# Transposed attention values, fewer stacked loads and a two-step offset in a fused decoder kernel

## The diff under test

The values' product is turned round: the values (17 columns) are the stationary operand and the exponentials stream, 256 and then 128 columns a head, into one quadrant of 32 rows of a bank for each head. After every two pairs ScalarE copies the bank, TensorE turns it back with two transposes, and VectorE divides. The pairs' queries and keys are laid out in DRAM so that a unit takes three loads. The scan runs from the first step of the loop, the maxima of pairs 0 to 5 are taken two a step behind the first three scans, and the attention of pair s is done at step s + 2; the loop has 34 steps. The rows of the maxima move to another bank and shrink from 96 to 24. The diff, cut to its core:

```diff
-LEAD = 5
+LEAD, OFF = 5, 2
...
 WO_BANKS = (4, 5, 0, 1)
...
-            def split_out(c, n, tile, part):
-
-                sp.dma_start(parts[n].rearrange("(k p) w t -> w p k t", k=KD)[part, :, :, c * 512:c * 512 + 512],
-                             tile[:, :, c * 512:c * 512 + 512]).then_inc(ev("parts%d" % c), 16)
+            def split_out(b, n, tile, part):
+
+                ts = slice(b * S, (b + 1) * S)
+                if n == 0:
+                    sp.dma_start(parts[0][b, :, :, :, part].rearrange("v j d k t -> (v j d) k t"), tile[:, :, ts]
+                                 ).then_inc(ev("parts%d" % (b % 2)), 16)
+                else:
+                    for k in range(KD):
+                        sp.dma_start(parts[1][b, :, :, part, :, k].rearrange("v j d t -> (v j) d t"), tile[:, k, ts]
+                                     ).then_inc(ev("parts%d" % (b % 2)), 16)
 
...
 
                 if v >= 4:
                     sp.wait_ge(ev("st_mm"), 4 * (v - 3))
-                b, us = v // 4, slice(2 * (v % 4), 2 * (v % 4) + 2)
-                q, k = (parts[n].rearrange("(u j d) w t -> j (d w) u t", j=2, d=HD)[:, :, us, b * S:(b + 1) * S]
-                        for n in range(2))
+                elif v >= 2:
+                    sp.wait_ge(ev("s_mm"), 4 * (v - 2) + 1)
+                b, n = v // 4, v % 4
                 for j in range(2):
-                    for rep in range(2):
-                        row = 64 * j + 32 * rep
-                        sp.dma_start(QSR[v % 4][row:row + 32, :, j, :].bitcast(F32), q[j]
-                                     ).then_inc(ev("stack%d" % (v % 2)), 16)
-                        for w in range(2):
-                            sp.dma_start(KSR[v % 4][row + w:row + 32:2, :, :].bitcast(F32), k[j, rep::2]
-                                         ).then_inc(ev("stack%d" % (v % 2)), 16)
+                    sp.dma_start(QSR[v % 4][64 * j:64 * j + 64, j].bitcast(F32),
+                                 parts[0][b, n, j].rearrange("d w u t -> (d w) (u t)").unsqueeze(0).broadcast_to(
+                                     [2, 2 * HD, 2 * S])).then_inc(ev("stack%d" % (v % 2)), 16)
+                sp.dma_start(KSR[v % 4].bitcast(F32), parts[1][b, n].rearrange(
+                    "j r d u t -> (j r d) (u t)").unsqueeze(1).broadcast_to([64, 2, 2 * S])
+                             ).then_inc(ev("stack%d" % (v % 2)), 16)
 
             b_scratch(0)
             b_scratch(1)
@@ -357,26 +365,40 @@
...
+            def parts_out(b):
+                if b % 2 == 0:
+                    sp.wait_ge(ev("hi"), 2 * b + 2)
+                split_out(b, 0, QHI.bitcast(F32), 0)
+                if b % 2 == 0:
+                    sp.wait_ge(ev("lo"), 2 * b + 2)
+                split_out(b, 0, QT, 1)
+                if b % 2 == 0:
+                    sp.wait_ge(ev("hi"), 2 * b + 4)
+                split_out(b, 1, KHI.bitcast(F32), 0)
+                if b % 2 == 0:
+                    sp.wait_ge(ev("lo"), 2 * b + 4)
+                split_out(b, 1, KT, 1)
+
+            parts_out(0)
+            parts_out(1)
+            sp.wait_ge(ev("parts0"), 16 * 6)
+            sp.wait_ge(ev("zero"), 1)
+            stacks(0)
+            stacks(1)
+            parts_out(2)
+            parts_out(3)
+            sp.wait_ge(ev("parts0"), 16 * 12)
+            sp.wait_ge(ev("parts1"), 16 * 12)
+            sp.wait_ge(ev("zero"), 2)
+            sp.wait_ge(ev("dt_sum"), KD)
+            stacks(2)
+            stacks(3)
             for s in range(0, 2 * NS, 2):
                 if s // 2 + 2 < NS:
                     b_row(s // 2 + 2)
-                if s // 2 + 4 < NPAIR // 2:
-                    stacks(s // 2 + 4)
+                v = (s - OFF) // 2 + 4
+                if 4 <= v < NPAIR // 2:
+                    stacks(v)
 
             sp.wait_ge(ev("st_mm"), 2 * NPAIR)
             get("wkv", WKV)
@@ -404,7 +426,7 @@
             get("w2_2", W2[2])
             for name in load:
                 sp.wait_ge(load[name], whole[name])
-            sp.wait_ge(ev("x_final"), 1)
+            sp.wait_ge(ev("own_ready"), 4)
             sp.dma_start(out, XO[:]).then_inc(ev("stored"), 16)
...
 
                 if j == 0:
                     act.wait_ge(ev("mx"), GP * (g + 1))
-                    act.activation(MXR[:, :, :, 0:2 * GP], MX[:].unsqueeze(2).broadcast_to([P, 2, 3, 2 * GP]), ACT.Copy
+                    act.activation(MXR[:], MX[:, g % 2].unsqueeze(2).broadcast_to([P, 2, 3, 2 * GP]), ACT.Copy
                                    ).then_inc(ev("mr"), 1)
                 act.wait_ge(ev("t_mm"), 3 * g + j + 1)
-                act.activation(MR[0:96, g % 2, :], bank[0][0:96, 0:2 * P], ACT.Copy).then_inc(ev("mr"), 1)
-
-            def exponentials(s):
-
-                act.wait_ge(ev("st_mm"), 2 * s + 1)
-                if s >= 2:
-                    act.wait_ge(ev("o_mm"), s - 1)
-                act.activation(PX[:, s % 2, 0:2 * S], bank[KT0_BANK][:], ACT.Exp).then_inc(ev("exp0"), 1)
-                act.wait_ge(ev("st_mm"), 2 * s + 2)
-                act.activation(PX[:, s % 2, 2 * S:3 * S], bank[KT1_BANK][:, 0:2 * P], ACT.Exp).then_inc(ev("exp0"), 1)
+                act.activation(MR[PART:PART + 6 * GP, g % 2, :], bank[O_BANK][PART:PART + 6 * GP, 0:S], ACT.Copy).then_inc(ev("mr"), 1)
+
+            def exponentials(s, kt):
+
+                act.wait_ge(ev("st_mm"), 2 * s + kt + 1)
+                if kt == 0:
+                    if s >= 2:
+                        act.wait_ge(ev("o_mm"), s - 1)
+                    act.activation(PX[:, s % 2, 0:2 * S], bank[KT0_BANK][:], ACT.Exp).then_inc(ev("exp0"), 1)
+                else:
+                    act.activation(PX[:, s % 2, 2 * S:3 * S], bank[KT1_BANK][:, 0:2 * P], ACT.Exp
+                                   ).then_inc(ev("exp0"), 1)
+
+            def heads_out(g):
+
+                act.wait_ge(ev("o_mm"), 2 * g + 2)
+                act.activation(OV[:], bank[O_BANK][:, 0:S], ACT.Copy
+                               ).then_inc(ev("o_out"), 1)
 
             for i in range(4):
                 values_out(i)
             act.wait_ge(ev("dt_sum"), KD)
             act.wait_ge(ev("a_neg"), 1)
             decay(0)
-            for j in range(3):
-                max_parts(0, j)
-            act.wait_ge(ev("parts1"), 16 * 4)
-            for s in range(NPAIR):
-                turnover = s % GP == GP - 1 and s // GP + 1 < NGRP
+            for m in range(2 * NS + OFF):
+                s = m - OFF
+                g = (s + 1) // GP
+                turnover = s % GP == GP - 1 and 0 < g < NGRP
+                if s == 0:
+                    act.wait_ge(ev("parts0"), 16 * 12)
+                    act.wait_ge(ev("parts1"), 16 * 12)
+                    max_parts(0, 0)
                 if turnover:
-                    max_parts(s // GP + 1, 0)
-                exponentials(s)
+                    max_parts(g, 0)
+                    max_parts(g, 1)
+                elif s >= 2 and s % 2 == 0:
+                    heads_out(s // 2 - 1)
+                if m + 1 < 2 * NS:
+                    decay(m + 1)
+                if s == 0:
+                    max_parts(0, 1)
+                    max_parts(0, 2)
                 if turnover:
-                    max_parts(s // GP + 1, 1)
-                if s + 1 < 2 * NS:
-                    decay(s + 1)
-                if turnover:
-                    max_parts(s // GP + 1, 2)
+                    max_parts(g, 2)
+                if 0 <= s < NPAIR:
+                    for kt in range(2):
+                        exponentials(s, kt)
+            heads_out(NPAIR // 2 - 1)
 
...
             def attention_out(g):
 
-                b, half = g // 2, g % 2
-                dve.wait_ge(ev("o_mm"), GP * (g + 1))
-                o = bank[O_BANK][:, 0:4 * GP * (HD + 1)].rearrange("p (t h d) -> p t h d", t=2, h=2 * GP)
+                b, n = g // 4, g % 4
+                dve.wait_ge(ev("o_t"), g + 1)
+                o = bank[O_BANK][:, 0:S].rearrange("p (t h d) -> p t h d", t=2, h=4)
                 own(dve.reciprocal(rden[:], o[:, :, :, HD]))
                 dve.tensor_tensor(
-                    ATT[:, 2 * b:2 * b + 2, half * P:(half + 1) * P].rearrange("p t (h d) -> p t h d", h=2 * GP),
-                    o[:, :, :, 0:HD], rden[:].unsqueeze(3).broadcast_to([P, 2, 2 * GP, HD]), ALU.mult
+                    ATT[:, 2 * b:2 * b + 2, 64 * n:64 * n + 64].rearrange("p t (h d) -> p t h d", h=4),
+                    o[:, :, :, 0:HD], rden[:].unsqueeze(3).broadcast_to([P, 2, 4, HD]), ALU.mult
                 ).then_inc(ev("on0"), 1)
 
-            for n in range(LEAD):
-                maxima(n)
             for m in range(2 * NS):
                 scan(m)
                 read_out(m)
-                if m + LEAD < NPAIR:
-                    maxima(m + LEAD)
-                if m >= GP and m % GP == 0:
-                    attention_out(m // GP - 1)
```

(167 more changed lines are left out.)

11 lines of the change are left out of this document (6 added, 5 removed).

## What the kernel has to compute

```python
# attention of layer 0: B, S, E = 4, 256, 256; 16 heads of 16
attn = jnp.einsum('bhsd,bhtd->bhst', q, k) / np.sqrt(D).astype(np.float32)
attn = jnp.where(causal[None, None], attn, NEG_INF)
attn = jax.nn.softmax(attn, axis=-1)
out = jnp.einsum('bhst,bhtd->bhsd', attn, v)
out = out.transpose(0, 2, 1, 3).reshape(B, S, E)
return _bitlinear(out, w_o)
...
# scan of layer 0: 16 states, 256 channels, 4 x 256 tokens
def step(state, inp):
    d, b, c, u = inp
    dA = jnp.exp(d[..., None] * A)
    state = state * dA + (d * u)[..., None] * b[:, None, :]
    y = jnp.einsum('bdn,bn->bd', state, c)
    return (state, y)
```

## Baseline

| what | value |
|---|---|
| median of the runs | 483.52 us (481.61 to 485.09) |
| profiled execution | 484.0 us, span of its slowest core 482.3 us |
| granted TensorE clock over the span, mean of that core | 0.789 |
| TensorE busy, whole span | 404.0 us (84%) |
| VectorE, product with the broadcast row (L1022) | 1222 ns, once a step |
| VectorE, the two maxima of a pair (L1003, L1006) | 689 and 417 ns, once a step |
| ScalarE, decays (L645) | 680 ns, twice a step |
| ScalarE, exponentials (L664, L666) | 597 and 382 ns, once a step |
| last piece of the attention's output written (L1034) | 276.0 us after the start of the span |
| load of the next stage's weights (wkv), issue to landing | 9.0 us |

### Profiler output for the unedited kernel

One profiled execution on the slowest core, in us unless ns is written; L12 is line 12 of the kernel. 1 busy time (PEld: TensorE's weight loads), 2 busy tenths in 40 slices (PEclk: granted clock), 3 DMA queues, 4 the chain that ended last, 5 costly groups with the idle time before them and its releaser, 6 DMA issues. The chain is left out here.

```text
span 482.3 us, 5986 instructions; the slowest of 8 cores (475.6 to 482.3 us)
## 1 busy us (share of the span) xinstructions
PE 404.0 (84%) x2055; PEld 300.0 (62%) x2055; DVE 324.5 (67%) x615; ACT 219.0 (45%) x452; POOL 225.1 (47%) x164
## 2 busy tenths in 40 slices
PE   5998334699989999989998859688868998799997
PEld 3443123577777777777776724456645977696665
DVE  2989941677778687778777697889997323543422
ACT  2649611235344434344435114879943623571311
POOL 8553971286868787878788870005820000000000
PEclk9889855557595757595759567889999879999999
DMA  8704443333333333332310400310066814000000
GB/s 217 239 7 147 146 115 145 95 95 88 87 89 87 91 84 91 86 97 79 87 45 0 177 0 0 99 77 0 1 239 179 301 67 174 1 1 0 2 0 11
DMA packets 19984, 42.77 MB, mean 89 GB/s; under 512 B 4169, under 2 KB 13394, under 8 KB 18674
## 3 DMA queue, kind: packets, MB, share of 16 engines
q1 hardware_dynamic: 19954, 42.40, 28.4%
HBM read 37.99 MB, written 4.39 MB: 88 GB/s over the span
## 5 line engine op out<-in xcount | busy, mean ns | idle before, releaser
L507 POOL TENSOR_TENSOR Y<-Y,PROD 128x1024 f32<-128x1024 f32 x32 | 75.3, 2355 | 51.1 <-DVE PROD L1022 51.1
L497 POOL TENSOR_TENSOR scan_mem<-DTU,QTC 128x1024 f32<-128x1024 f32 x32 | 75.4, 2356 | 1.2 <-DVE DTU L997 1.2
L1014 DVE TENSOR_TENSOR_SCAN DA<-decays,scan_mem 128x1024 f32<-128x1024 f32 x32 | 73.0, 2280 | 4.2 <-ACT decays L645 2.6
L1276 PEld LDWEIGHTS bank<-ATTN,PRT 128*128 128x128 f32 x384 | 66.3, 265 | 1.0 <-ACT PRT L664 0.9
L1276 PE MATMUL bank<-ATTN,PRT 128*128 128x17 f32 x384 | 66.1, 316 | 0.6 <-ACT PRT L664 0.6
L1003 DVE TENSOR_REDUCE MX<-bank 128x2 f32<-128x512 f32 x32 | 22.1, 689 | 54.4 <-PE bank L1276 54.4
L1276 PE MATMUL bank<-KST,QST 128*128 128x128 f32 (+1 forms) x128 | 36.7, 403 | 21.3 <-DMA KST<-k_parts 19.5
L645 ACT ACTIVATE decays<-UD,A 128x510 f32<-128x510 f32 x64 | 41.4, 680 | 23.3 <-DVE DA L1014 17.0
L664 ACT ACTIVATE PRT<-bank 128x512 f32<-128x512 f32 x32 | 19.1, 597 | 56.2 <-PE bank L1276 56.2
L1276 PEld LDWEIGHTS bank<-KST,QST 128*128 128x128 f32 x128 | 29.0, 278 | 24.0 <-DMA KST<-k_parts 20.5
L1276 PE MATMUL bank<-QST,KST 128*128 128x512 f32 x64 | 41.0, 641 | 0.2 <-ACT MR L657 0.2
(11 more groups left out here) (347 smaller groups left out, 860.7 us busy)
## 6 DMA issues: line engine op xcount, KB each, us to landing
QTC<-rows_b SPq DMA_DIRECT2D x16, 512.0 KB, 4.0
QST<-q_parts SPq DMA_DIRECT2D x64, 64.0 KB, 2.4
KST<-k_parts SPq DMA_DIRECT2D x128, 32.0 KB, 2.3
WEA<-we_dram SPq DMA_DIRECT2D x4, 768.0 KB, 10.3
QK<-wkv_dram SPq DMA_DIRECT2D x1, 2048.0 KB, 9.0
WQ<-wq_dram SPq DMA_DIRECT2D x1, 2048.0 KB, 8.1
UD<-wo_dram SPq DMA_DIRECT2D x1, 2048.0 KB, 8.5
X<-x_dram SPq DMA_DIRECT2D x1, 1024.0 KB, 7.8
```

The lines of the kernel that those rows point to most:

```text
L497: pool.tensor_tensor(DBU[:, half].rearrange("p (k n) -> p k n", k=KD), DTU[:, :, cs], BROW[:, i % 2, cs].unsqueeze(1).broadcast_to([P, KD, ...
L507: pool.tensor_tensor(ys, ys, PROD[:, m % 2].rearrange("p (k b) l -> p k (b l)", k=KD), ALU.add).then_inc(ev("y_acc"), 1)
L1014: dve.tensor_tensor_scan(ST.rearrange("p g l -> p (g l)"), decays[:], DBU[:, m % 2], 0.0, ALU.mult, ALU.add).then_inc(ev("scan"), 1)
L1276: return pe.matmul(o, l, r, start=start, stop=stop)
```

## Timing with the edit

Change in run time: +1.9%.

The changed kernel takes 492.1 us (median of 4 runs, 491.35 to 497.67) against 484.3 us for the kernel before, measured beside it: a ratio of 1.019, with an interval of 1.010 to 1.028. It is slower by about 2%, where 458.5 us was forecast. The profiled span is 489.6 us (before: 482.3 us). Some executions of any kernel here run a few per cent longer at a lower clock, and the ratios are taken over the others.

The account below looks back on a forecast made before the run. The prediction took VectorE and GpSimd to bound the loop at 5.0 us a step, with a clock of about 0.9. Sum: 483.5 - 22 (loop) - 4 (start) - 2 (last steps) + 3 (weights) = 458.5 us, range 446 to 474.

Parts of the forecast that it names:

- the shorter issue of the loads: At the start: the scan fills VectorE's 13 us idle stretch, but only about 4 us come through, from issuing loads faster.
- The clock: In the loop: TensorE's granted clock rises from 0.64 to about 0.9, as the array streams nearly all the time.
- The price of the turned product: In the loop: seven units of 128 columns cost about 2.9 us at half clock and 1.4 at full.
- at half clock nothing is gained: In the loop: turned product and transposes cost about 2.9 us at half clock, against 2.69 us for the old product.
- The pace: In the loop: a step falls from about 5.7 us to 5.0 us, set by VectorE and GpSimd.
- 22 + 2 us: Attention loop: 32 steps at the quicker pace save about 22 us; the last two steps, without scan, gain 2 us.
- The start: Before the loop's steady part: VectorE's 13 us idle stretch is filled by the scan, of which about 4 us come through.
- The next stage's weights: After the attention: weights are asked for at the last scores, now closer to the end; 3 us lost.
- The strongest other side: In the loop: clock stays near half, pace 6.1 us, time about 492 us; slower by over 1% given 0.07.
- Its pace of 6.1 us: Rival's loop step at near half clock: TensorE pays the transposes and 2.9 us for the product's 2.69.

## Review

### Why the prediction was wrong

**The main cause.** Since the change the queries of a unit (the stacks of two pairs of heads) come in two loads whose source repeats 32 rows twice, as a pattern with a slowest dimension of 2. Such a load is carried by few DMA engines: in each unit there are about 4 us in which only a tenth of them is busy and about 50 GB/s move, and the unit lands 8 to 9 us after its last issue. TensorE waited 37 us for these units between 110 and 250 us. With the same bytes taken in four loads of 32 plain rows and nothing else altered, the last load landed within about 3 us, the wait was gone, and the kernel took 447.5 us instead of 492.1 us. These 44.6 us are more than the whole difference of 7.8 us to the kernel before. The Trainium skill states the rule, in "DMA: Bandwidth & Descriptors", section "Why a DMA increments its semaphore by 16 and not by 1": the number of DMA engines is the largest up to 16 that divides the slowest dimension of both sides. By it these loads get 2 engines, and loads of 32 rows get 16; the trace agrees, as about 50 GB/s in the tail is an eighth of the peak of 403 GB/s elsewhere, and 2 is an eighth of 16.

**The second condition.** The slow landing hurts this much only because the change also put the scores for the maxima ahead of the transposed scores. The transposed scores set a buffer free, and the scores for the maxima need the next unit; with the swap the load has about one step in place of two. With only this order put back and the slow loads kept, the kernel took 459.7 us and the wait fell to under 4 us. Either edit alone breaks the stall; with both the kernel took 455.7 us, so that behind the old order quick loads are worth 4 us, and once the loads are quick the new order is the better one by 8 us. The kernel before had about the same delay from release to landing (7.1 us to issue twelve loads and 2.6 us for a load of keys to land), but two steps to hide it in. The load of the scan's row, issued right behind the stacks, seems to lengthen the landing: in the kernel with the order put back it took 8.4 to 9.4 us with the row 2 to 4 us behind, and about 5.8 us with the row later. This was not tested by itself.

**The step that failed.** The prediction, 458.5 us, took the three loads as a gain of 4 us, "from the shorter issue of the loads", and left them out of the loop's pace. It counted the issues and never asked how long a load of the new shape takes, nor how long it has between release and need. Shorter issue was true (1.6 us a unit and not 7.1), but the landing grew from 2.6 to over 8 us and took it all back. At the start, too, the first transposed scores came 6.6 us later than before (95.3 and 88.7 us), not earlier: the slow loads of the first units held up the writes of the keys' parts behind them, and GpSimd waited 8.2 us for these writes. With the queries in four loads that wait was 1.8 us, and the first transposed scores stood at 88.9 us.

**Sizes, with the loads mended.** The rest of the argument can be read from the kernel with four loads for the queries.
- The clock: 0.9 was expected in the loop; it was 0.90 between 100 and 225 us, against 0.66 before. This was right, and even the stalled kernel had 0.81.
- The price of the turned product was about twice too high. The prediction took 0.82 us for two products of 128 columns, but that row is of four weight loads (PEld) of 96 columns and not of products. From it came 2.9 us at half clock and 1.4 us at full for the turned product and its transposes, and "at half clock nothing is gained". Measured, the turned product takes 1.5 us at half clock and 0.84 us at full, and the transposes about 0.2 us a pair, where the product as it was takes 2.7 and 1.5 us. So turning gains about 1 us a pair at half clock too, before the clock changes.
- The pace: 5.0 us a step was expected; it was 4.8 us. From the first transposed scores to the last write of the attention's output there passed 152.0 us against 187.3 us before: 35 us saved, where 22 + 2 us had been taken. The changed kernel needed 189.2 us for it, 37.2 us more than the mended one, about as much as TensorE waited for the loads.
- The start: 4 us were expected, and none came; the first transposed scores stood at 88.9 us, before at 88.7 us. The loads of the third unit were asked for 2.9 us earlier (75.8 and 78.7 us), but the attention no longer waited for them: VectorE now takes the maxima behind its scans, and ScalarE could copy those of the first four pairs only at 80.4 us, before at 75.5 us. This is read from the two traces and was not tested.
- The next stage's weights: a loss of 3 us was expected. TensorE's wait for them did grow, from 3.6 to 5.5 us, but what follows the attention took 205.1 us in all, before 206.3 us, so that no loss is left in the sum.

**The strongest other side was the wrong one.** It was to be a clock that stays low, ending at 492 us. The time ended there almost to the microsecond, but the clock did rise; the number agreed by chance. Its pace of 6.1 us rested on the price that was too high, and named the transposes beside a 2.9 us that already holds them. A low clock is real elsewhere: with the product of values put back as it was (its results not used), in the kernel with mended loads, the clock of the slowest core was 0.62 and the time 489.1 us. So turning the product is worth about 40 us, and nearly all of the gain over the kernel before hangs on it. How much of that is the clock and how much the shorter product is not separated. One core gives an estimate: the core with the highest clock in that run had 0.89, almost that of the kernel with the product turned (0.90), and still took 460.3 us, 14 us more than the slowest core there.

### What to carry to other kernels

Fewer and larger loads are not quicker by themselves. Where rows are repeated, look at the slowest dimension of both sides of the load: keep a long one there, or use one load for each copy. Look also at the DMA share while it is under way: a long stretch at a tenth with one transfer in flight means that most engines have nothing to do. Before two pieces of work in a loop change places, find which one frees a buffer and which one needs it filled again, and compare the time between them with issue plus landing.

### What the runs showed of the hardware that was not expected

- A repeated source of [2, 32, 512] f32 words (128 KB a load, two loads in flight) moved at about 50 GB/s with a DMA share of a tenth; the same rows in two loads of 64 KB landed in 2.2 us each.
- Two cores with the same program can settle at different clocks. In the kernel whose values' product streamed 17 columns a weight load, a TensorE busy for 23.8 us in 25 kept a clock of 0.57 on one core, while another core had 0.93 in the same stretch with 21.8 us busy. With 256 and 128 columns streaming, the clock was 0.93 with only 18.6 us busy. The Trainium skill, in "TensorE: Matmul & The Clock Gate", section "Part 1: The HAM clock gate (the "warmup" mystery)", says that the default is the throttled state and that activity releases it. The trace of the changed kernel agrees: behind a wait of 4.3 us for a unit, two records of 256 columns took 0.79 us (half clock, 1.2 GHz), where the same two had taken 0.51 us (full clock) 7.8 us earlier, amid other work. In the rows above, the lower clock went with the higher busy share, so that the busy time in a profile does not by itself tell the clock.
